# Decays in PSUM, r read from its bank, and one transfer of v a tile in a recurrence on eight cores

## What was changed

The decays repeated along the free axis are written by ScalarE, with the second exponential in the same instruction, to 888 of the 896 elements that half a state tile needs in two PSUM banks that lie side by side; VectorE zeroes the other 8 once. There is one such buffer. A tile's scan becomes two, each over half of the tile with the same decays. The product with r reads the bank in which TensorE left r; banks 4 and 5 are kept for that, one for each batch row, and from there on four banks go round. The repeated v of a tile comes by one DMA of 128 rows in place of eight of 16 rows. The copy of r in SBUF is still made for the bonus product.

```diff
+LATE_TURNS, R_BANK = (0, 1, 2, 3), (4, 5)
+HALF_ST = RS * LQ // 2
...
-        w_rep, v_rep = ([part(after_mlp, 2 * i + k, ST) for k in range(2)] for i in range(2))
+        v_rep = [part(after_mlp, 2 + k, ST) for k in range(2)]
...
+        wide = ctxm.enter_context(nc.psum_tensor("wide", [P, 1024], F32))
+        bank += [wide[:, 0:512], wide[:, 512:1024]]
+        w_rep = wide[:, 0:HALF_ST]
+        w_rep3 = w_rep.rearrange("p (j t) -> p j t", t=LQ)
...
             def channels(b, kind):
...
-                columns(("P", b, kind), Wrec[kind], mixed[b][kind])
+                if kind == "r":
+                    tiles.turns = LATE_TURNS
+                columns(("P", b, kind), Wrec[kind], mixed[b][kind], R_BANK[b] if kind == "r" else None)
...
-                for h in range(GH):
-                    sp.dma_start(v_rep[slot][h * RS:(h + 1) * RS, :], src[h, :].partition_broadcast(RS)
-                                 ).then_inc(v_rep_in[slot], 16)
+                sp.dma_start(v_rep[slot], src.unsqueeze(1).to_broadcast([GH, RS, RS * LQ])).then_inc(v_rep_in[slot], 16)
...
                 for e in range(E):
-                    last_ = nc.scalar.activation(EW[:, e, :], tile(name)[:, e * LQ:(e + 1) * LQ], ACT.Exp,
+                    last_ = nc.scalar.activation(w_late[b][:, e, :], tile(name)[:, e * LQ:(e + 1) * LQ], ACT.Exp,
                                                  bias=col("decay", e))
                 last_.then_inc(freed(name), 1)
-                evacuated(act, name)
-                act.wait_ge(late_zeroed, b + 1)
-                nc.scalar.activation(w_late[b][:, :, 1:LQ], EW[:, :, 0:LQ - 1], ACT.Exp, scale=-1.0).then_inc(decayed, 1)
             def repeat_w(b, e):
...
-                if before:
-                    last, done = scan_at(b, e - 2)
-                    act.wait_ge(s_ready[last], done + 1)
-                nc.scalar.activation(w_rep[slot].rearrange("p (j t) -> p j t", j=RS),
-                                     w_late[b][:, e, :].unsqueeze(1).to_broadcast([P, RS, LQ]), ACT.Copy
-                                     ).then_inc(w_rep_done[slot], 1)
+                evacuated(act, ("DC", b))
+                act.wait_ge(firsts_zeroed, 1)
+                if b * E + e:
+                    act.wait_ge(scanned, b * E + e)
+                nc.scalar.activation(w_rep3[:, :, 1:LQ],
+                                     w_late[b][:, e, 0:LQ - 1].unsqueeze(1).to_broadcast([P, RS // 2, LQ - 1]), ACT.Exp,
+                                     scale=-1.0).then_inc(w_rep_done, 1)
...
             def scan(b, e):
...
-                own.step(nc.vector.tensor_tensor_scan(out=S[slot], data0=w_rep[rep_slot], data1=S[slot], initial=0.0,
-                                                      op0=ALU.mult, op1=ALU.add))
-                own.settle()
+                for half_ in range(2):
+                    s = part(S[slot], half_, HALF_ST)
+                    last_ = nc.vector.tensor_tensor_scan(out=s, data0=w_rep, data1=s, initial=0.0, op0=ALU.mult,
+                                                         op1=ALU.add)
+                last_.then_inc(scanned, 1)
+                dve.wait_ge(scanned, b * E + e + 1)
...
                 s = S[slot].rearrange("p (j t) -> p j t", j=RS)
-                nc.vector.tensor_tensor(s, s, r_c[b][:, e, :].unsqueeze(1).to_broadcast([P, RS, LQ]), ALU.mult
+                r = tile(("P", b, "r"))[:, e * LQ:(e + 1) * LQ]
+                nc.vector.tensor_tensor(s, s, r.unsqueeze(1).to_broadcast([P, RS, LQ]), ALU.mult
                                         ).then_inc(s_ready[slot], 1)
```

More of the change, by code:

```diff
@@ L104, in __init__ @@
     def __init__(self):
-        self.done, self.opened, self.at, self.turn = 0, [0] * 8, {}, 0
+        self.done, self.opened, self.at, self.turn, self.turns = 0, [0] * 8, {}, 0, TURNS
     def open(self, bank):
@@ L208, in build @@
         TA = [after_scores[:, 5 * N + 2 * b * LQ:5 * N + 2 * (b + 1) * LQ] for b in range(NB)]
-        EW = by_tile(part(flat(probT, "rt"), 0))
         v_hj = by_tile(part(flat(probT, "rt"), 2))
@@ L230, in build @@
         rdx = S1[0:LQ, :, :].rearrange("p j t -> p (j t)")[:, 0:D]
-        bank = [ctxm.enter_context(nc.psum_tensor(f"bank{k}", [P, 512], F32)) for k in range(8)]
+        bank = [ctxm.enter_context(nc.psum_tensor(f"bank{k}", [P, 512], F32)) for k in range(6)]
+        wide = ctxm.enter_context(nc.psum_tensor("wide", [P, 1024], F32))
+        bank += [wide[:, 0:512], wide[:, 512:1024]]
+        w_rep = wide[:, 0:HALF_ST]
+        w_rep3 = w_rep.rearrange("p (j t) -> p j t", t=LQ)
         def col(name, e):
@@ L268, in build @@
         mixed_ready = sem("mixed_ready")
-        late_zeroed = sem("late_zeroed")
         kv_done = [sem(f"kv_done{k}") for k in range(SLOTS)]
-        w_rep_done = [sem(f"w_rep_done{k}") for k in range(2)]
+        firsts_zeroed, w_rep_done, scanned = sem("firsts_zeroed"), sem("w_rep_done"), sem("scanned")
         s_ready = [sem(f"s_ready{k}") for k in range(SLOTS)]
-        decayed = sem("decayed")
         bonus_ready, ku_ready = sem("bonus_ready"), sem("ku_ready")
@@ L304, in scan_at @@
             return (b * E + e) % SLOTS, (b * E + e) // SLOTS
-        def decays_at(b, e):
-            return (b * E + e) % 2, (b * E + e) // 2
         def later(b, e):
@@ L324, in turn_bank @@
                 tiles.turn += 1
-                return opened(TURNS[tiles.turn % len(TURNS)])
+                return opened(tiles.turns[tiles.turn % len(tiles.turns)])
             def closed(instruction, name, k):
@@ L336, in product, with columns @@
                 return last_
-            def columns(name, w, src):
-                k = turn_bank()
+            def columns(name, w, src, k=None):
+                k = turn_bank() if k is None else opened(k)
                 for e in range(E):
@@ L791, in shift @@
                     pool.wait_ge(params_in, 16 * PARAMS)
-                ready(pool, ("O", 1))
-                nc.gpsimd.memset(w_late[b][:, :, 0:1], 0.0).then_inc(late_zeroed, 1)
             def kv(b, e):
                 slot, before = scan_at(b, e)
-                pool.wait_ge(v_rep_in[slot], 16 * (P // RS) * (before + 1))
+                pool.wait_ge(v_rep_in[slot], 16 * (before + 1))
                 if e == 0:
@@ L1025, in mean @@
                 ready(act, name)
-                slot, before = decays_at(b, e)
-                act.wait_ge(w_rep_done[slot], before + 1)
+                act.wait_ge(w_rep_done, b * E + e + 1)
                 nc.scalar.activation(w_late[b][:, e, :], tile(name)[:, 0:LQ], ACT.Square).then_inc(sq_ready, 1)
@@ L1192, in proj @@
                     normalised("pre", b)
+                    if b == NB - 1:
+                        evacuated(dve, ("PJ", 0))
+                        nc.vector.memset(w_rep3[:, :, 0:1], 0.0).then_inc(firsts_zeroed, 1)
             def shift(b, _):
@@ L1218, in scan @@
                 slot, before = scan_at(b, e)
+                dve.wait_ge(kv_done[slot], before + 1)
+                dve.wait_ge(w_rep_done, b * E + e + 1)
+                for half_ in range(2):
[4 more added lines that the diff above has]
+                dve.wait_ge(scanned, b * E + e + 1)
                 if e == 0:
                     evacuated(dve, ("P", b, "r"))
-                dve.wait_ge(kv_done[slot], before + 1)
-                rep_slot, rep_before = decays_at(b, e)
-                dve.wait_ge(w_rep_done[rep_slot], rep_before + 1)
-                own.step(nc.vector.tensor_tensor_scan(out=S[slot], data0=w_rep[rep_slot], data1=S[slot], initial=0.0,
-                                                      op0=ALU.mult, op1=ALU.add))
-                own.settle()
                 s = S[slot].rearrange("p (j t) -> p j t", j=RS)
-                nc.vector.tensor_tensor(s, s, r_c[b][:, e, :].unsqueeze(1).to_broadcast([P, RS, LQ]), ALU.mult
+                r = tile(("P", b, "r"))[:, e * LQ:(e + 1) * LQ]
+                nc.vector.tensor_tensor(s, s, r.unsqueeze(1).to_broadcast([P, RS, LQ]), ALU.mult
                                         ).then_inc(s_ready[slot], 1)
```

## What the kernel has to compute

```python
w = jnp.exp(-jnp.exp(time_decay + jnp.tanh(xw @ td_w1) @ td_w2)).reshape(b, l, h, s_)
r = (xr @ Wr.T).reshape(b, l, h, s_)
k = (xk @ Wk.T).reshape(b, l, h, s_)
v = (xv @ Wv.T).reshape(b, l, h, s_)
def step(s, rkvw):
    r_t, k_t, v_t, w_t = rkvw
    a = k_t[..., :, None] * v_t[..., None, :]
    out = jnp.einsum('bhi,bhij->bhj', r_t, u * a + s)
    s = a + w_t[..., :, None] * s
    return (s, out)
```

## Baseline

| what | value |
|---|---|
| time, three runs | 303.17, 326.39 (median), 328.42 us |
| profiled execution | span 300.9 us (cores 297.9 to 300.9), beside the 303.17 of the lowest run |
| busy | PE 254.2, VectorE 153.2, ScalarE 105.6, GpSimd 92.6 us |
| eight scans (L1224) | 46.2 us: four of 3.88, four of 7.63 to 7.69 |
| eight multiplies by r (L1228) | 21.3 us, 2.02 to 5.59 each |
| first scan starts, last multiply ends | 181.6 and 263.3 us |
| DMA between 160 and 198 us | 80 to 90% of the queues' time, 114 to 131 GB/s |
| TensorE clock granted, 180 to 198 and 224 to 250 us | 0.72 and 0.67 of full speed |

### Its profile

How to read it: one execution, slowest core, us unless ns; L and a number is a source line. 1 busy time by engine, 2 the same in 40 slices (tenths; PEclk the granted TensorE clock), 3 DMA queues, 4 the chain that set the end, 5 groups by cost and what they waited for, 6 DMA issues and landing times.

```text
span 300.9 us, 4288 instructions; the slowest of 8 cores (297.9 to 300.9 us)
## 1 busy us (share of the span) xinstructions
PE 254.2 (84%) x1676; PEld 176.5 (59%) x1676; DVE 153.2 (51%) x227; ACT 105.6 (35%) x275; POOL 92.6 (31%) x60
## 2 busy tenths in 40 slices
PE   7869999999999999999999973798562857578994
PEld 5549445556568699744569963586461744145461
DVE  0301035215683300003355349699999999978421
ACT  0250156455472143200143791255323258020510
POOL 1200300000020200001001059969999949921000
PEclk9988999999999999999999999589595869779999
DMA  7889999970000026520001999798699200000000
GB/s 168 228 243 229 328 316 268 313 238 5 0 2 2 0 94 192 187 87 0 2 0 33 148 131 139 105 155 138 79 137 318 87 3 0 0 0 2 0 31 31
DMA packets 17907, 33.37 MB, mean 111 GB/s; under 512 B 3936, under 2 KB 5600, under 8 KB 17888
## 3 DMA queue, kind: packets, MB, share of 16 engines
q1 hardware_dynamic: 16640, 30.96, 43.7%
q10 hardware_dynamic: 1248, 2.15, 2.8%
HBM read 32.19 MB, written 0.92 MB: 110 GB/s over the span
## 4 chain that ended last, share of the span: by engine, by line
PE 53%; DVE 19%; DMA 10%; issue 8%; POOL 5%; SPq 2%; ACTq 1%; ACT 1%; POOLq 0%; DVEq 0%
PE bank L334 33%; PE bank L526 9%; DMA Wq<-in_wq 6%; DVE HT L1224 4%; DVE S L1224 4%; DVE Wk L1224 4%; DMA ring<-v_scratch 3%; PE bank L426 3%; SPq L686 2%; DVE V L1243 2%; PE bank L416 2%; POOL V L815 2%; PE bank L439 1%; POOL S L808 1%; POOL V L822 1%
## 5 line engine op out<-in xcount | busy, mean ns | idle before, releaser
L334 PE MATMUL bank<-YT,ring 128*128 128x112 f32 (+1 forms) x192 | 27.2, 302 | 0.9 <-DVE YT L1095 0.9
L334 PEld LDWEIGHTS bank<-YT,ring 128*128 128x128 f32 x192 | 26.6, 191 | 1.7 <-issue 1.7
L1122 DVE CUSTOM_DVE_ANT_0 sm<-bank,maskb 112x375 f32<-112x375 f32 x32 | 15.6, 544 | 20.3 <-PE bank L416 20.3
L1154 DVE TENSOR_TENSOR X<-bank,X 112x512 f32<-112x512 f32 x6 | 4.1, 691 | 41.8 <-PE bank L526 33.5
L596 PE MATMUL bank<-V,head_sum 128*128 128x112 f32 (+1 forms) x36 | 11.5, 446 | 14.0 <-POOL V L815 10.9
L334 PE MATMUL bank<-ctx_t,Wk 128*128 128x375 f32 x64 | 22.8, 502 | 0.5 <-DMA ctx_t<-in_ctxT 0.5
L334 PE MATMUL bank<-Wv,ctx_t 128*125 128x512 f32 x48 | 21.3, 593 | 0.0
L1014 ACT ACTIVATE ring<-V 128x1792 f32<-128x1792 f32 x8 | 13.6, 1706 | 19.8 <-DVE HT L1228 8.5
L891 ACT ACTIVATE sm<-sm,nm 112x375 f32<-112x375 f32 x32 | 19.0, 600 | 0.9 <-DVE nm L1122 0.9
L1224 DVE TENSOR_TENSOR_SCAN Wk<-ring,Wk 128x1792 f32<-128x1792 f32 x3 | 19.2, 6389 | 0.0
L808 POOL TENSOR_TENSOR Wk<-Wv,KT 128x1776 f32<-128x1776 f32 x3 | 17.2, 5732 | 0.2
(11 more groups left out here) (166 smaller groups left out, 508.7 us busy)
## 6 DMA issues: line engine op xcount, KB each, us to landing
ring<-v_scratch SPq DMA_DIRECT2D x40, 112.0 KB, 6.6
ring<-in_fc SPq DMA_DIRECT2D x4, 1024.0 KB, 18.3
ring<-in_pj SPq DMA_DIRECT2D x4, 1024.0 KB, 5.2
Wv<-v_scratch SPq DMA_DIRECT2D x24, 112.0 KB, 5.3
Wk<-in_wk ACTq DMA_DIRECT2D x4, 256.0 KB, 6.6
Wq<-in_wq ACTq DMA_DIRECT2D x1, 1024.0 KB, 17.5
Wv<-in_wv SPq DMA_DIRECT2D x1, 1024.0 KB, 17.2
Wc<-in_wc SPq DMA_DIRECT2D x1, 1024.0 KB, 23.5
```

Source lines behind the costliest of these rows:

```text
L334: last_ = nc.tensor.matmul(out_ap, pairs[k][0], pairs[k][1], start=(k == 0), stop=(k == len(pairs) - 1))
L1122: nc.vector.tensor_tensor_reduce(out=sm[0:LQ, slot, :], in0=tile(name)[0:LQ, 0:LK], in1=maskb[:, :], scale=-SCALE, scalar=3.0e38, op0=ALU. ...
```

## On the chip

The edit saved 4.5% of the run time.

| | before | after |
|---|---|---|
| undisturbed runs | 303.17, 304.44, 304.67, 306.5 us | 288.83, 290.96, 292.89 us |
| median of all six | 305.59 us | 303.12 us |
| ratio, undisturbed runs | 1 | 0.9547 (0.9442 to 0.9653) |
| one core's eight scans | 46.2 us (3.88 to 7.69 each) | 31.4 us (3.93 each) |
| its eight multiplies by r | 21.3 us (2.02 to 5.59) | 16.2 us (2.02 each) |

Scans and multiplies are of core 4 before and of core 3 after. *Medians of the cores; "store of v" is the issue that writes v of the first batch row to DRAM. The kernel is 4.5% faster, 13.8 us of the 304.6 that is the median of the undisturbed runs before.

A forecast was written before the change was run, and what follows sets the result against it. The recurrence on VectorE, eight scan-and-multiply pairs, was taken to bound the kernel. About 22 us saved less 4 allowed gave 18 to 20 off the lowest time, 303.17: 284 us, range 274 to 308.

The forecast's parts named there:

- The terms on VectorE: Eight scans at 3.9 us each remove 15.2 us; multiplies, 21.3 us together, come to 8 x 2.0, removing 5 more.
- half of the 82 us: Recurrence, 181 to 263 us of the profiled execution: half that time was called VectorE and GpSimd keeping each other out.
- One issue a tile in place of eight brings v in a few us sooner: Transfer of v: one DMA issue a tile brings v to GpSimd a few us earlier.
- VectorE has other work until 181 us: Before the recurrence: earlier v helps little, since VectorE is busy with other work until 181 us.
- The allowance of 4 us: Given back: ScalarE waiting for scans, four banks for TensorE instead of six, about three table loads; 4 us in all.
- The three more table loads: ScalarE: writing decays with Exp between SiLU and Sqrt adds about three table loads of 1.28 us.
- the forecast's strongest rival (304 us): ScalarE's scan waits hold TensorE back some 2.5 us in eight rounds, 20 us: not faster; within 2% 0.05, slower 0.03.

## Review

### Why the prediction was right, and where it was not

**The main cause.** Before the change, VectorE's scans and multiplies took both operands from SBUF, and so did GpSimd's products of k and v; the two engines excluded each other, an instruction of one waiting for that of the other to end. A scan took 3.88 us alone and 7.63 to 7.69 behind a product, a product 3.95 us alone and 5.8 behind a multiply. With decays and r read from PSUM, all eight scans take 3.93 us and all eight multiplies 2.02, beside products of 3.95 (one, beside a VectorE product of two SBUF operands, 4.30). That the gain hangs on these two reads is shown: with decays and r both read from SBUF again and all else of the change kept, the kernel was 1.5% slower than before (ratio 1.0153, 1.0104 to 1.0203), where the whole change has 0.9547 (0.9442 to 0.9653). The decays are the larger part: with them alone back in SBUF the ratio was 0.9804 (0.9645 to 0.9963), with r alone 0.9576 (0.9458 to 0.9693), which the times do not tell from the change. The exclusion is what the Trainium skill states in "SBUF — State Buffer", section "Who interferes with whom": a VectorE instruction with two SBUF inputs contends with a GpSimd instruction that reads SBUF, and the second to issue waits for the first to end; one with at most one SBUF input, outside the two-port modes that the section names, does not. The traces agree, for the scan too: 7.63 to 7.69 us and 3.93.

**The terms on VectorE were sized right.** Forecast: 15.2 us from the scans and 5 from the multiplies. Measured, the profiled core before against core 3 after: 46.2 to 31.4, which is 14.8, and 21.3 to 16.2, which is 5.1. On core 3 before and after it is 10.9 and 7.9, together 18.8 in place of 19.9. GpSimd's first product for the bonus term took 1.13 us on core 3 in place of 2.90, and TensorE's wait for it came down from 8.9 to 3.4, also as forecast. One sentence of the forecast is too large by its own sum: VectorE and GpSimd keeping each other out was called half of the 82 us, and the 20 us it adds up to are a quarter.

**"One issue a tile in place of eight brings v in a few us sooner" failed.** The forecast counted the issues and not how the transfer itself runs. GpSimd started on the first tile 14.0 us after the store of v with one DMA, 12.5 with eight before the change, and in the second batch row its products started 7.6, 10.1 and 9.4 us apart on core 3, where VectorE needs 5.95 us for a tile. An estimate from the traces says why v can set the pace at all: a tile's repeated v is 128 by 1,792 float32, 0.92 MB, which at the 123.5 to 134 GB/s measured takes 6.8 to 7.4 us. On core 3 GpSimd waited for v ahead of all eight tiles, 43.3 us, against two tiles and 16.9 us before, and VectorE's seventh scan waited for GpSimd on every core, 2.3 to 4.9 us. With eight DMAs a tile put back into the changed kernel GpSimd's waits were 24.1 us, no scan on any core waited for GpSimd, and the last multiply ended 4.6 us earlier; with the second row's transfers of v left out no scan waited either, it ended 3.8 us earlier, and the ratio was 0.9343 (0.9296 to 0.9389). So by the traces the one DMA a tile is a part of the change that loses: an engine made faster met the next supplier. The time of the kernel with eight DMAs (ratio 0.9449, 0.9339 to 0.9559) is not told from that of the change by its interval; the trace is what tells them apart.

**"VectorE has other work until 181 us" left out TensorE.** The first scan started 22.7 us after the store of v, 2.5 later than before. TensorE waited 1.9 us for ScalarE to load a table and empty the decays, because r now has to go into bank 4 and the decays were still in it, and VectorE's mixing products came later. On core 3 the 32 matmuls behind the wait took 5.42 us, not 3.83, at a granted clock of 0.69 of full speed over them, a mean of its two levels, 1.2 and 2.4 GHz; cores 1 and 4 show the same, while on cores 0, 2 and 5 they took 3.80 at 1.00 behind the same wait. Exchanging the banks took the wait away, but on core 3 VectorE's product then ran into GpSimd's and took 3.24 us for 0.62, so that the first scan came only 1.0 us sooner and not 3.6.

**The allowance of 4 us was too small, and partly for other things.** The three more table loads came, and one delays the first normalisation by part of a 2.1 us wait. But ScalarE's waits for the scans, which hold TensorE back in the forecast's strongest rival (304 us), are hardly seen in VectorE's idle time: the next decays take 0.92 us and lie under the 2.02 of the multiply. TensorE did wait for ScalarE twice, 4.3 and 6.7 us on core 3, while VectorE went on. About 6 us were given back (19.9 on VectorE against 13.8 in the times): mostly v that came late and a first scan that started late. The balance by the trace: 15.2 us less between first scan and last multiply, 2.5 more ahead of it, 1.6 less behind it, together 14.3; the times say 13.8. Forecast were 18 to 20. The time forecast from the lowest run, 284 us, was 289 to 293 in undisturbed runs.

**How much the range proves.** The forecast's range, 274 to 308 us, holds the time before the change (303.17 to 306.5 us in the runs compared) and the rival's 304 us, so that the measured time lies in it says little. What bears the forecast out is the mechanism, on VectorE and with both operands put back; the net saving, 13.8 us, was forecast as 18 to 20.

**Still open.** Why the repeated reading of v moves only 123.5 to 134 GB/s, and why one DMA a tile is the slower; in the second row 1 MB weight loads follow it. In times, the kernel with eight DMAs and the one with the exchanged banks (0.9493, 0.9376 to 0.961) are not told from the change, and the two together were not tried.

### What to carry to other kernels

Where VectorE and GpSimd work side by side, look in the timeline for instructions of the same shape whose time is bimodal (3.88 and 7.7 us), and for a tiny one that takes as long as the other engine's: then move one operand of the VectorE instruction to PSUM, the longest instruction first. Here the last multiply ended 7.4 us later with the scan's operand put back, 2.5 with the multiply's, and 16.3 with both. Ask next what feeds the engine that became free; here it was the transfer of v, with products starting up to 10.1 us apart against 5.95 a tile on VectorE. Before giving a result its own PSUM bank, look up who holds that bank at that moment.

### What the runs showed of the hardware

- Two VectorE instructions with one PSUM operand each (a scan of 2 x 896 elements in 3.93 us, a multiply of 1,792 in 2.02) are about as fast as with both in SBUF (3.88 for the scan in one piece, and 2.02) and do not lengthen a GpSimd product of 3.95 us.
- The waiting is for whole instructions: before, GpSimd's copy of 128x16 elements took 3.8 us beside a scan, 0.21 alone.
- One DMA for 128 rows, whose source is 8 rows repeated 16 times, kept the DMA engines 0.52 busy, eight DMAs of 16 rows 0.92 to 0.95, at 126 to 128 GB/s on core 3. The Trainium skill says in "DMA: Bandwidth & Descriptors", section "Rules for kernel authors", that an outermost dimension of fewer than 16 confines a DMA to at most that many engines; the share of one half, with 8 outermost, agrees. The rate, 123.5 GB/s against 131.5 and 134 as medians of six cores, fell by 6 to 8% only, so the number of engines was not the main bound of these reads.
- After the same 1.91 us wait of TensorE, the 32 matmuls for r took 5.42 us on core 3, where the granted clock from 170 to 180 us was 0.83 of full speed, and 3.80 us on core 5, where it was 1.00.
